# Query projection in float16 halves, split by GpSimd, with the turn of a query inside the down product two batches on

## What was changed

Once per launch GpSimd splits the query weights into a float16 high part and the float16 rest. For each batch it does the same with the normalised query, in one buffer: it waits for the norm and for the turn of the query before. TensorE turns both halves by eight float16 transposes into one PSUM bank, and projects by twelve float16 matmuls (high by high, low weight by high query, high weight by low query) in place of eight float32 ones. The turn of query b no longer follows down product b + 1; it stands between the two row tiles of down product b + 2, and its projection behind that product. ScalarE clears the three stacks in halves between its work on the queries, clears the value slots behind the high halves of query 3 (before: behind those of query 1), and places the selector rows of the first stack in halves; the selector rows of the other two are GpSimd's, behind the value slots.

```diff
--- before.py
+++ after.py
@@ -205,7 +205,9 @@
         KS = gu(3072, 6144, F16).rearrange("p (z u e k) -> p z u e k", z=3, u=PAIRS, e=2)
         QS = gu(9216, 3072, F16).rearrange("p (z u q) -> p z u q", z=3, u=PAIRS)
         QN = by_slot(H[:, :, :].rearrange("p t d -> p (t d)")[:, 1536:2560], QT)
-        QTr = by_slot(H[:, :, :].rearrange("p t d -> p (t d)")[:, 2560:3584], DC)
+        QHL = H[:, :, :].rearrange("p t d -> p (t d)")[:, 3584:4096].bitcast(F16).rearrange("p (z c d) -> p z c d", z=2, c=QT)
+        QTr = H[:, :, :].rearrange("p t d -> p (t d)")[:, 2560:3584].bitcast(F16).rearrange("p (s n) -> p s n", s=2)
+        WQ = AT[:, 1].rearrange("p c d -> p (c d)").bitcast(F16).rearrange("p (z n) -> p z n", z=2)
         OT = gu(12288, 1024).rearrange("p (g q) -> p g q", g=4)
         ON = gu(13312, 512).rearrange("p (c d) -> p c d", c=QT)
         ONT = gu(13824, 512).rearrange("p (c d) -> p c d", c=DC)
@@ -438,8 +440,26 @@
                 pool.wait_ge(s_("ui_ready"), 2 * k + 2)
                 pool.tensor_tensor(GUI[:, k, 0:O_SHARE], MQP[k % 2], UI[k][:, 0:O_SHARE], ALU.mult).then_inc(s_("o_pool"), 1)
 
+            def split_weights():
+
+                pool.wait_ge(s_("w1_ps"), 2)
+                w = AT[:, 0].rearrange("p c d -> p (c d)")
+                pc.step(pool.tensor_copy(WQ[:, 0], w))
+                pc.step(pool.tensor_tensor(WQ[:, 1], w, WQ[:, 0], ALU.subtract))
+
+            def split_query(b):
+
+                pool.wait_ge(s_("qn_ready"), b + 1)
+                if b >= 1:
+                    pool.wait_ge(s_("qt_ps"), b)
+                pc.step(pool.tensor_copy(QHL[:, 0], QN[:, b % 2]))
+                pool.tensor_tensor(QHL[:, 1], QN[:, b % 2], QHL[:, 0], ALU.subtract).then_inc(s_("q_split"), 1)
+
+            split_weights()
             rsqrt_batch("q", 0, 0)
+            split_query(0)
             rsqrt_batch("q", 1, 1)
+            split_query(1)
             def v_slot(b, z):
                 for c in range(QT):
                     last = pool.tensor_copy(VX[:, z, c, :, 0:DK], VV[:, ds(2 * b + c, 1), :].rearrange("p a (h v) -> p (a h) v", h=HEADS))
@@ -447,10 +467,18 @@
 
             for b in range(2, 5):
                 rsqrt_batch("q", b, b % 2)
+                split_query(b)
             pool.wait_ge(s_("values_clear"), 2)
             for b in range(3):
                 rsqrt_batch("q", 5 + b, (5 + b) % 2)
+                split_query(5 + b)
                 v_slot(b, b)
+
+            pool.wait_ge(s_("v_slot"), 3)
+            for z in (1, 2):
+                pool.wait_ge(s_("sel_placed"), z)
+                pool.tensor_copy(KS[96:128, z].rearrange("p u e k -> p (u e) k"), sel[96:128].unsqueeze(2).broadcast_to([32, HEADS, S])).then_inc(s_("sel_placed"), 1)
+            pool.wait_ge(s_("sel_placed"), 3)
 
             pool.wait_ge(s_("mn_ready"), 2)
             for n in range(4):
@@ -785,7 +813,7 @@
 
             def query_norm(b):
                 if b >= 2:
-                    dve.wait_ge(s_("qt_ps"), b - 1)
+                    dve.wait_ge(s_("q_split"), b - 1)
                 batch_norm("q", lambda c: QN[:, b % 2, c:c + 1], b, b % 2).then_inc(s_("qn_ready"), 1)
 
             def query_low(b):
@@ -1203,7 +1231,9 @@
             def place_query(b):
 
                 act.wait_ge(s_("qt_ps"), b + 1)
-                cp(QTr[:, b % 2].rearrange("p c d -> p (c d)"), bank(4 + b % 2)).then_inc(s_("qt_sb"), 1)
+                if b >= 2:
+                    act.wait_ge(s_("q_ps"), b - 1)
+                cp(QTr[:, b % 2], bank16(4 + b % 2)).then_inc(s_("qt_sb"), 1)
 
             def query_high(b):
 
@@ -1212,13 +1242,20 @@
                     last = act.activation(KH[:, b, g], bank(7 - b % 2)[:, g * S:g * S + S], ACT.Identity, bias=bqk[:, 0, g:g + 1])
                 last.then_inc(s_("qh_ready"), 1)
 
-            def clear_stack(z):
-
-                act.activation(KS[0:96, z].rearrange("p u e k -> p (u e k)").bitcast(F32), ones[0:96, 0:1].broadcast_to([96, PAIRS * S]), ACT.Copy, scale=0.0).then_inc(s_("stacks_clear"), 1)
-
-            def place_sel(z):
-
-                act.activation(KS[96:128, z].rearrange("p u e k -> p (u e) k"), sel[96:128].unsqueeze(2).broadcast_to([32, HEADS, S]), ACT.Copy).then_inc(s_("sel_placed"), 1)
+            def clear_stack(z, part):
+
+                half_ = KS[0:96, z, PAIRS // 2 * part:PAIRS // 2 * (part + 1)].rearrange("p u e k -> p (u e k)").bitcast(F32)
+                last = act.activation(half_, ones[0:96, 0:1].broadcast_to([96, PAIRS * S // 2]), ACT.Copy, scale=0.0)
+                if part:
+                    last.then_inc(s_("stacks_clear"), 1)
+
+            def place_sel(z, part):
+
+                heads = slice(HEADS // 2 * part, HEADS // 2 * (part + 1))
+                half_ = KS[96:128, z].rearrange("p u e k -> p (u e) k")[:, heads]
+                last = act.activation(half_, sel[96:128, heads].unsqueeze(2).broadcast_to([32, HEADS // 2, S]), ACT.Copy)
+                if part:
+                    last.then_inc(s_("sel_placed"), 1)
 
             def clear_values():
 
@@ -1232,20 +1269,29 @@
                 round_o(b)
             place_query(0)
             round_o(B - 1)
+            act.wait_ge(s_("oi_ready"), B)
+            clear_stack(0, 0)
+            query_high(0)
             place_query(1)
-            act.wait_ge(s_("oi_ready"), B)
-            clear_stack(0)
-            query_high(0)
-            clear_stack(1)
+            clear_stack(0, 1)
+            query_high(1)
+            clear_stack(1, 0)
+            place_query(2)
+            clear_stack(1, 1)
+            query_high(2)
+            clear_stack(2, 0)
+            place_query(3)
+            clear_stack(2, 1)
+            query_high(3)
+            clear_values()
+            place_query(4)
             act.wait_ge(s_("sel_ready"), 1)
-            for b in range(2, B - 1):
-                place_query(b)
-                query_high(b - 1)
-                if b == 2:
-                    clear_stack(2)
-                    clear_values()
-                elif b < 6:
-                    place_sel(b - 3)
+            place_sel(0, 0)
+            query_high(4)
+            place_sel(0, 1)
+            place_query(5)
+            place_query(6)
+            query_high(5)
             def place_max(b, slot, half_, at=6):
 
                 act.wait_ge(s_("mt_ps"), b + 1)
@@ -1540,6 +1586,8 @@
                 for q in range(QT):
                     if q == 1:
                         first_maxima(b, 0)
+                        if b >= 2:
+                            turn_query(b - 2)
                     n = 0
                     for k in range(IC):
                         for oz, wz in ((0, 0), (0, 1), (1, 0)):
@@ -1550,8 +1598,14 @@
 
             def turn_query(b):
 
-                pe.wait_ge(s_("qn_ready"), b + 1)
-                four_transposes(bank(4 + b % 2), QN[:, b % 2]).then_inc(s_("qt_ps"), 1)
+                pe.wait_ge(s_("q_split"), b + 1)
+                to = bank16(4 + b % 2)
+                for z in range(2):
+                    for q in range(QT):
+                        for c in range(DC):
+                            at = z * 2 * D + c * S + q * P
+                            last = pe.transpose(to[:, at:at + P], QHL[:, z, q, c * P:c * P + P], ident16[:, :])
+                last.then_inc(s_("qt_ps"), 1)
 
             def project(b):
 
@@ -1559,8 +1613,12 @@
                 if b >= 2:
                     pe.wait_ge(s_("q_parts"), b - 1)
                 for g in range(DC):
-                    for c in range(DC):
-                        last = mm(bank(7 - b % 2)[:, g * S:g * S + S], AT[:, 0, c, g * P:g * P + P], QTr[:, b % 2, c], start=(c == 0), stop=(c == DC - 1))
+                    n = 0
+                    for wz, xz in ((0, 0), (1, 0), (0, 1)):
+                        for c in range(DC):
+                            last = mm(bank(7 - b % 2)[:, g * S:g * S + S], WQ[:, wz, c * D + g * P:c * D + g * P + P],
+                                      QTr[:, b % 2, xz * 2 * D + c * S:xz * 2 * D + c * S + S], start=(n == 0), stop=(n == 5))
+                            n += 1
                 last.then_inc(s_("q_ps"), 1)
 
             def smax(b, n, slot, at=0):
@@ -1582,8 +1640,6 @@
 
             for b in range(B - 1):
                 down(b)
-                if b >= 1:
-                    turn_query(b - 1)
                 if b >= 2:
                     project(b - 2)
                 if b == 4:
```

## The program it belongs to

```python
def _L0_ffn_ref(x, w_gate, w_up, w_down):
    ...
    o = act_qdq(gate * up)
    return o @ lpbq_dequant(w_down).T

def _L1_xattn_ref(q, k, v, Wq, bq, Wk, bk, Wv, bv, Wo, bo):
    ...
    def proj(x, W, b):
        y = jnp.einsum('bsd,ed->bse', x, W) + b
        return y.reshape(B, S, H, dk).transpose(0, 2, 1, 3)
    Q = proj(q, Wq, bq)
    ...
    scores = jnp.einsum('bhqd,bhkd->bhqk', Q, K)
    attn = jax.nn.softmax(scores, axis=-1)
    out = jnp.einsum('bhqk,bhkd->bhqd', attn, V)
    ...

x = x + jnp.tanh(g_xattn[0]) * _L0_xattn_ref(_layernorm(x), ctx, ctx, mask)
x = x + jnp.tanh(g_ffn[0]) * _L0_ffn_ref(_layernorm(x), ...)
x = x + jnp.tanh(g_xattn[1]) * _L1_xattn_ref(_layernorm(x), ctx, ctx, ...)
x = x + jnp.tanh(g_ffn[1]) * _L1_ffn_ref(_layernorm(x), ...)
```

## The kernel as it stood

| | |
|---|---|
| median of 3 runs | 467.19 us (467.17 to 467.29) |
| profiled execution, its own time | 467.4 us |
| its span | 465.5 us |
| granted TensorE clock, mean | 0.98 |
| PE busy (matmul) | 408.7 us, 88% |
| DVE busy | 365.1 us, 78% |
| ACT busy | 327.6 us, 70% |
| POOL busy | 139.3 us, 30% |
| down products, first to last start | 214.5 to 261.9 us |

### Its profile

One profiled execution on the slowest core, in us unless ns is written; L12 is line 12 of the kernel. 1 busy time (PEld: TensorE's weight loads), 2 busy tenths in 40 slices (PEclk: granted clock), 3 DMA queues, 4 the chain that ended last, 5 costly groups with the idle time before them and its releaser, 6 DMA issues.

```text
span 465.5 us, 7799 instructions
## 1 busy us (share of the span) xinstructions
PE 408.7 (88%) x2737; PEld 256.5 (55%) x2737; DVE 365.1 (78%) x754; ACT 327.6 (70%) x470; POOL 139.3 (30%) x120
## 2 busy tenths in 40 slices
PE   2999899789999929988899888999999998869974
PEld 2889688545544404456788653545655554533343
DVE  2779957756877997997878876788898883477997
ACT  4747488686658886878577568787777778429970
POOL 3111199530006777540211104300110100005626
PEclk9999999999999968989999989999999999999999
DMA  8930100603100000000044212122022000000005
GB/s 260 347 117 0 46 0 2 180 29 128 33 3 0 0 0 1 0 1 0 1 131 131 58 39 67 34 68 69 7 63 68 1 0 1 1 0 0 2 0 182
DMA packets 35072, 24.09 MB, mean 52 GB/s; under 512 B 3552, under 2 KB 34400, under 8 KB 34912
## 3 DMA queue, kind: packets, MB, share of 16 engines
q1 hardware_dynamic: 34464, 23.67, 16.7%
q10 hardware_dynamic: 576, 0.00, 0.1%
HBM read 17.37 MB, written 6.29 MB: 51 GB/s over the span
## 4 chain that ended last, share of the span: by engine, by line
PE 57%; DVE 25%; ACT 9%; issue 5%; POOL 2%; DMA 1%; DVEq 0%; SPq 0%; ACTq 0%; POOLq 0%
PE PS L1472 15%; PE PS L1617 7%; PE PS L1570 5%; PE PS L1547 5%; PE PS L1605 4%; DVE GU L801 4%; PE PS L1563 3%; PE PS L1335 3%; PE PS L1381 3%; PE PS L1363 2%; PE PS L1638 2%; DVE gmx L955 2%; PE PS L1395 1%; PE PS L1402 1%; DVE GU L948 1%
## 5 line engine op out<-in xcount | busy, mean ns | idle before, releaser
L801 DVE TENSOR_REDUCE GU<-PS 128x2 f32<-128x512 f32 x128 | 82.2, 681 | 18.0 <-PE PS L1570 16.6
L1472 PE MATMUL PS<-KQ,W 128*128 128x512 f16 x396 | 89.6, 386 | 4.4 <-ACT GU L1174 3.8
L1258 ACT ACTIVATE GU<-PS 128x512 f32<-128x512 f32 x128 | 73.5, 598 | 26.5 <-PE PS L1605 24.8
L1472 PEld LDWEIGHTS PS<-KQ,W 128*128 128x128 f16 x396 | 38.8, 99 | 51.0 <-ACT GU L1174 4.1
L371 POOL TENSOR_TENSOR brstd<-bvare,half 128x2 f32<-128x2 f32 x16 | 11.9, 746 | 160.4 <-DVE bvare L872 105.4
L1010 ACT ACTIVATE GU<-PS 128x512 f32<-128x512 f32 (+1 forms) x64 | 40.0, 657 | 22.0 <-PE PS L1472 11.6
L1570 PE MATMUL PS<-GU 96*128 96x512 f16 x128 | 45.8, 384 | 9.4 <-DVE GU L801 5.7
L1605 PE MATMUL PS<-GU 128*128 128x256 f16 x256 | 48.3, 273 | 1.8 <-ACT GU L1258 1.5
L432 POOL TENSOR_TENSOR GU<-GU 128x1024 int32<-128x1024 int32 x12 | 28.1, 2357 | 32.2 <-DVE GU L706 32.2
L1605 PEld LDWEIGHTS PS<-GU 128*128 128x128 f16 x256 | 22.6, 98 | 21.8 <-ACT GU L1258 7.5
L1547 PE MATMUL PS<-W,GU 128*128 128x256 f16 x288 | 33.1, 272 | 1.4 <-issue 1.4
(11 more groups left out here) (211 smaller groups left out, 861.3 us busy)
## 6 DMA issues: line engine op xcount, KB each, us to landing
GU<-k_scratch SPq DMA_DIRECT2D x48, 64.0 KB, 2.4
GU<-q_scratch SPq DMA_DIRECT2D x24, 128.0 KB, 2.6
k_scratch<-KQ SPq DMA_DIRECT2D x4, 512.0 KB, 5.4
q_scratch<-KQ SPq DMA_DIRECT2D x32, 64.0 KB, 1.7
out<-H SPq DMA_DIRECT2D x16, 128.0 KB, 1.8
GU<-in_ctx SPq DMA_DIRECT2D x4, 256.0 KB, 3.5
GU<-in_mask_BxS_ik SPq DMA_DIRECT2D x1, 1024.0 KB, 7.5
ui<-in_ctx SPq DMA_DIRECT2D x4, 256.0 KB, 5.9
```

The lines of the kernel that those rows point to most:

```text
L801: dve.tensor_reduce(NMX[:, c, 2 * u:2 * u + 2], bank(at + c).rearrange("p (e k) -> p e k", e=2), AX.X, ALU.max, negate=True).then_inc(s_(" ...
L1258: act.activation(PT[:, u, e].rearrange("p c q -> p (c q)"), bank(2 + e), ACT.Exp).then_inc(s_("pt_ready"), 1)
L1472: last = mm(out_, W0[:, n, wz, d * 768 + j * P:d * 768 + j * P + P], XT[xz][:, d, TW * c:TW * c + TW], start=(e == 0 and d == 0), stop=(e ...
```

## A guess before measuring

TensorE was taken to set the pace, then VectorE with the maxima after the late clearing. Only projections 5 to 7 (0.4, 0.8, 0.4 us) less 0.2 of waits counted: -1.4 us, 465.8, range 463.8 to 468.0.

## Timing with the edit

Run time went up by 0.89%.

The kernel after takes 471.76 us (median of 18 runs, 469.85 to 475.37), the kernel before 467.18 beside it (18 runs, 465.84 to 470.50): a ratio of 1.0089, 95% interval 1.0065 to 1.0113. It is slower; forecast were 465.8 us and a range of 463.8 to 468.0. The span of the profiled execution is 470.2 us, where it was 465.5. The runs of the kernel before lie at two levels, 13 of these 18 at 465.8 to 467.5 us and 5 at 470.0 to 470.5, so its median on another chip depends on how many fall on each.

A forecast was written before the change was run, and what follows sets the result against it.

The forecast's parts named there:

- The gain per projection: Each query projection: twelve float16 matmuls at 1.31 us replace eight float32 ones at 1.73, gaining 0.42 us.
- The first turn waiting for the split: First query turn: also waits for GpSimd's split, estimated at 2 us, after the norm; starts near 226.3 us.
- The value slots: Down stage: clearing them (2.75 us) delays batch 5's root to near 252; VectorE then sets pace, stage ends near 262.
- The step that failed: From the first query turn on: TensorE works without a gap through the down product; no wait for loads counted.
- The clock: Down stage: no low clock forecast; a lower clock entered only through projection 6's earlier 3.35 us.
- Behind the stage: After the last residual: projections 5, 6, 7 give 0.4, 0.8, 0.4 us, waits lose some 0.2; sum -1.4.
- The strongest way to the other side: GpSimd's splits take 3 us or slow VectorE; last batches' turns and maxima 2 to 3 us later; 468.5 us; slower 0.20.

## Review

### Why the prediction was wrong

The main cause: the change cleared the first stack of keys 3.0 us later on ScalarE, so its loads landed late, and TensorE stood still for 4.4 us before the first row maximum and then ran at 0.50 to 0.53 of its clock for some 3 us, which cost 1.4 more. The prediction had put nothing for this wait. Of the 4.7 us by which the query loads were issued later, the clearing explains 3.0; the other 1.75 are a longer store in the queue, whose cause stays open. A second cost, 2.56 us of VectorE idle time, came from clearing the value slots later. With both clearings moved ahead, and the rest of the change kept, the kernel took 463.47 us, against 471.76 as changed; the ratio to the kernel before was 0.9905 (0.9845 to 0.9964).

**The gain per projection: right.** Twelve float16 matmuls were priced at 1.31 us against 1.73 for eight float32 ones. The trace shows 1.31 from the start of a projection to what follows. Eight float16 transposes took the time of the four float32 ones (0.45 us, against 0.44 to 0.50). It also came out in the whole stage: with both clearings moved ahead it took 40.7 us from the first residual to the last, against 42.7 before.

**The first turn waiting for the split: right.** It was put at 226.3 us and came at 226.65, in a trace that was 0.38 late from the start. The split was put at 2 us from a subtraction of 1.27; it took 1.85 from start to end, 0.61 for the copy and 1.16 for the subtraction. The Trainium skill, "GPSIMD Engine Reference", section 4.1, calls GpSimd about 2x slower than VectorE for two-input operations and roughly at line rate for one input. In this trace the two-input subtraction took 1.16 us and the one-input copy of the same 128x512 elements 0.61, which fits; in no run here does VectorE do either on this tile.

**The value slots: right in kind, not in place.** The wait of GpSimd's root, and VectorE idle behind it, were foreseen near 252 us with an end of the stage near 262; the idle time was 2.56 us, but it came at 256.7, on top of what had already been lost, and the last residual started at 268.34. With the value slots alone moved ahead the kernel took 469.99 us. That they would use up what the projections gave is borne out: with the first stack alone cleared early the stage took 44.5 us, and without the 2.0 us of waiting that were left it would be 42.5 (an estimate), against 42.7 before.

**The step that failed: the first stack was left out.** The prediction followed the late clearing of the value slots to GpSimd's root, but not the late clearing of the first stack to its reader, the first row maximum; it had TensorE at work without a gap there, and its sum has no wait for loads and no low clock behind one. The chain is: ScalarE's second half of the clearing (233.91, behind the copy of query 1, for which it waits) to the loads of the keys (235.04 in place of 232.04), to the store of query 0 issued behind them in the same queue, to the query loads (242.60 in place of 237.90), to the first maximum (246.30). Before, those loads had landed with about 1.8 us to spare: the last was issued at 239.0 and took 2.5 us to land, and it was wanted at 243.28. In the changed kernel it was issued at 243.5 and took 2.8 us. The change took the slack from both ends, since TensorE, faster by its projections, wanted the loads 1.4 us earlier, at 241.91. The delay of 4.7 us is 3.0 for the clearing and 1.75 for the longer first store, of which below. With the first stack alone cleared as early as before, the kernel took 467.59 us, the wait was 2.0 and no low clock followed.

**The clock: missed.** Behind the wait the down product's half of 18 matmuls took 3.18 us in place of 2.13, and 1.4 us were lost till the clock was back. In the kernel with the value slots alone moved ahead the same cost 2.9. The Trainium skill, "TensorE: Matmul & The Clock Gate", Part 1, has the clock at two levels, the lower after idling. The trace agrees: 0.50 to 0.53 behind 4.39 us of idling. The length of the idle stretch alone does not tell whether the clock falls: with the first stack alone cleared early it stayed at 1.00 behind 1.95 us, and in the kernel before it was 0.50 in projection 6, with an idle stretch of 1.91 us shortly ahead of it. TensorE's wait there and the window of the projection (us, busy of PE, PEld, DVE, ACT, POOL, granted clock, DMA share, GB/s), both before:

```profile
268.59 0.59 PE L1570 MATMUL PS<-GU 96*128 96x512 f16 x2 [1.91 <-ACT GU L1253]
269.30:272.60 3.30, 3.30 (x9) 2.45 (x9) 1.75 (x4) 1.98 (x3) 0.00 (x0) 0.50 0.26 77
```

An idle stretch on TensorE can therefore be paid twice, once as waiting and once at the low clock.

**Behind the stage: the sum right, its terms not.** Projections 5 to 7 were to give 0.4, 0.8 and 0.4 us and waits to take 0.2, together 1.4. From the last residual to the end it is 201.9 us in place of 203.3, and 201.9 in every variant of the changed kernel. But projection 6 gave 2.0 and not 0.8: it had run at the low clock (3.35 us) and now, at full clock, took 1.3 up to what followed. The waits took over 1 us and not 0.2, 0.76 of it TensorE's wait for the split of query 7. That the two misses cancel is luck. Why the clock held there, behind 1.72 us of idling, is not shown.

**The strongest way to the other side** was named as a slow split on GpSimd. It was the wrong one: the splits took 1.85 us, not 3, their waits (2.6 us) stayed in the kernel that took 463.47, and no VectorE instruction of the stage grew beside them.

What stays open: the first store of query 0 held the sync engine's queue for 2.12 us where it was 0.37 before, 1.71 us with the value slots alone moved, and with the first stack alone moved the query loads were issued 3.15 us behind the last store, where it was 1.27. In the kernel before with only ScalarE's new order the last of the query loads took 4.2 us to land, and 2.7 once GpSimd's copies were held back behind the last norm. The kernel with both moves shows none of this at its first loads. Without the longer store the wait would have been some 2.6 us instead of 4.4 in the changed kernel (an estimate: 4.4 less 1.75). No run took it apart.

### To carry to other kernels

When an engine's side work (clearing, filling) is put in another order, follow each piece to the transfer that it releases and to that transfer's reader, and compute the slack there in the trace; 3 us of delay on an engine that is 70% busy cost more than eight cheaper projections gave. When the reader becomes faster in the same change, the slack shrinks from both ends. Side work that others wait for belongs in front of an operation that may have to wait.

### What the hardware showed that was not expected

- VectorE's norm of two 128x256 float32 tiles in SBUF took 6.05 us in place of 0.73 when it met GpSimd's copies of 32x4096 float16, and ended within 0.2 us of them. Its two instructions took 2.38 and 3.74 us, and each ended just behind one of the two copies. With the copies held back the norm took 0.73 again, and the kernel 470.19 us in place of 476.63 (on two chips, where the kernel before took 469.66 and 469.92). The Trainium skill, "SBUF — State Buffer", sections "SBUF: two separate sides" and "Who interferes with whom", says that the two engines have a pair of ports in common which one instruction holds to its end while the other is blocked, and counts `tensor_scalar` among VectorE's operations that can take it. The traces agree. VectorE's row maxima, which read PSUM, kept their 0.64 us each beside GpSimd's copies, which agrees with the same section's word that `tensor_reduce` does not contend on this chip.
- The cost at the low clock varied with the same cause: after 4.4 us of idling, 1.4 us in one trace and 2.9 us in another. And one stretch of 1.91 us was followed by a clock of 0.50, while others of 1.95 and 1.72 us were followed by 1.00.
